# Local attention: residual state kept in the shifted form alone, and a new order of the pieces

## The diff under test

The state is kept only in tiles of 257 columns: the upper 64 features in columns 0 to 255, the lower 64 in columns 1 to 256, which is the shifted form with one column more. `halves` gives the two views; every update is two instructions of 64 partitions. The tile `y1`, the write of `y` and their semaphores are gone. Four pieces get a beat of their own inside: the second step of the norm (`rexp`), the subtraction of the maximum (`less`), the reciprocal (`rsum`) and the mask's multiply ahead of the scores (`mask`). All beats have new values.

```diff
@@ -621,24 +621,26 @@
 WINDOW_BEATS = {
-    "period": 53.94, "lag": 19.17, "qk0": -0.85, "turn0": 5.8, "square0": 1.07, "rnorm0": 3.08, "turned0": 8.64, "ss0": 2.32,
...
-    "hat1": 5.88, "cos1": 7.53, "rot1": 9.41, "sin1": 5.84, "qk2": 4.39, "turn2": 12.19, "square2": 6.99, "rnorm2": 7.79,
...
-    "cos6": 20.15, "sin6": 18.21, "qk7": 16.36, "turn7": 24.54, "square7": 19.34, "rnorm7": 20.72, "turned7": 26.52, "ss7": 21.12,
-    "hat7": 22.59, "cos7": -0.74, "rot7": 24.29, "sin7": 20.17, "score0": 10.58, "p_turn0": 17.88, "av0": 19.24, "exp0": 17.29,
...
-    "exp1": 18.98, "p_copy1": 25.19, "o_copy1": 27.71, "max1": 18.71, "sum1": 20.25, "norm1": 18.78, "score2": 19.78, "p_turn2": 26.73,
-    "av2": 29.36, "exp2": 26.19, "p_copy2": 30.24, "o_copy2": 35.3, "max2": 23.21, "sum2": 27.17, "norm2": 27.64, "score3": 24.79,
-    "p_turn3": 29.85, "av3": 34.03, "exp3": 31.19, "p_copy3": 33.17, "o_copy3": 37.23, "max3": 30.6, "sum3": 32.47, "norm3": 30.86,
...
-    "v_copy3": 12.16, "out0": 32.02, "out1": 37.22, "ffn": 40.65, "centre": 40.62, "y1": 44.72, "ln_square": 43.48, "var": 42.26,
...
+    "period": 54.38, "lag": 19.17, "qk0": -1.3, "turn0": 4.96, "square0": 0.69, "rnorm0": 4.03, "rexp0": -4.13, "turned0": 8.88,
+    "ss0": 3.55, "hat0": 4.49, "cos0": 5.87, "sin0": 5.29, "qk1": 0.65, "turn1": 7.87, "square1": 4.48, "rnorm1": 5.98, "rexp1": 0.1,
+    "turned1": 11.06, "ss1": 4.65, "hat1": 7.86, "cos1": 8.28, "rot1": 10.01, "sin1": 9.82, "qk2": 3.06, "turn2": 10.55, "square2": 7.15,
+    "rnorm2": 8.42, "rexp2": -16.09, "turned2": 15.83, "ss2": 7.91, "hat2": 9.01, "cos2": 11.8, "sin2": 11.96, "qk3": 4.95,
+    "turn3": 14.16, "square3": 8.85, "rnorm3": 9.39, "rexp3": -11.27, "turned3": 16.51, "ss3": 9.81, "hat3": 10.92, "cos3": 16.9,
+    "rot3": 12.24, "sin3": 13.62, "qk4": 7.08, "turn4": 17.85, "square4": 10.09, "rnorm4": 13.99, "rexp4": 2.3, "turned4": 17.86,
+    "ss4": 12.36, "hat4": 12.88, "cos4": 17.25, "sin4": 14.35, "qk5": 9.09, "turn5": 19.85, "square5": 15.12, "rnorm5": 3.39,
+    "rexp5": 2.98, "turned5": 21.45, "ss5": 13.74, "hat5": 17.6, "cos5": 17.65, "rot5": 20.14, "sin5": 16.46, "qk6": 14.95,
+    "turn6": 20.72, "square6": 16.8, "rnorm6": 8.38, "rexp6": -6.41, "turned6": 24.14, "ss6": 18.32, "hat6": 18.86, "cos6": 20.53,
+    "sin6": 18.88, "qk7": 17.44, "turn7": 23.79, "square7": 17.44, "rnorm7": 23.17, "rexp7": 6.69, "turned7": 26.95, "ss7": 20.97,
+    "hat7": 23.14, "cos7": -8.73, "rot7": 23.82, "sin7": 24.43, "mask0": 10, "score0": 4.32, "p_turn0": 17.57, "av0": 19.85,
+    "exp0": 16.28, "p_copy0": 18.37, "o_copy0": 23.4, "max0": 14.91, "less0": 8.92, "sum0": 17.61, "rsum0": 6.51, "norm0": 15.32,
+    "mask1": 13.76, "score1": 15.5, "p_turn1": 22.14, "av1": 24.05, "exp1": 17.61, "p_copy1": 25.13, "o_copy1": 29.14, "max1": 18.47,
+    "less1": 12.21, "sum1": 21.13, "rsum1": 9.73, "norm1": 21.89, "mask2": 19.83, "score2": 20.07, "p_turn2": 26.94, "av2": 28.59,
+    "exp2": 26.34, "p_copy2": 29.81, "o_copy2": 35.78, "max2": 23.77, "less2": 12.04, "sum2": 28.07, "rsum2": 16.93, "norm2": 29.43,
+    "mask3": 22.48, "score3": 25.98, "p_turn3": 30.74, "av3": 35.19, "exp3": 31.28, "p_copy3": 34.6, "o_copy3": 36.36, "max3": 31.33,
+    "less3": 23.25, "sum3": 31.97, "rsum3": 9.98, "norm3": 33.11, "values0": 2.43, "v_copy0": 4.75, "values1": 3.77, "v_copy1": 7.6,
+    "values2": 5.97, "v_copy2": 9.77, "values3": 8.04, "v_copy3": 13.96, "out0": 32.78, "out1": 38.08, "ffn": 41.84, "centre": 40.37,
+    "ln_square": 44.13, "var": 42.64, "rstd": 46.2, "ln_norm": 48, "up": 47.44, "gelu": 51.31, "y2": 55.25, "gated0": 52.45,
+    "gated1": 16.47, "gated2": 45.68, "down0": 50.08, "down1": 51.41, "down2": 40.99, "table": 1.46, "move": -10.99,
 }
@@ -713,6 +715,7 @@
         PARTS, UNITS = 4 * CH, 2 * CH
+        HALVES = slice(0, 64), slice(64, 128)
         UP = (2, 3, 0)
@@ -721,7 +724,7 @@
                 self.z, self.B = z, g.bank[4 * z:4 * z + 4]
-                self.y, self.ysh = g.y_all[:, T * z:T * z + T], sb("ysh", [128, T])
+                self.ysh = sb("ysh", [128, T + 1])
@@ -733,7 +736,7 @@
                 self.pr, self.mx, self.den = sb("pr", [128, 2, 8, 64]), sb("mx", [128, 2, 8]), sb("den", [128, 2, 8])
-                self.y1, self.xs = sb("y1", [128, T]), sb("xs", [128, T])
+                self.xs = sb("xs", [128, T + 1])
                 self.qk, self.squared, self.ssum = done("qk", PARTS), done("squared", PARTS), done("ssum", PARTS)
@@ -744,14 +747,18 @@
                 self.av, self.o_copied, self.out = done("av", UNITS), done("o_copied", UNITS), done("out", CH)
-                self.shifted, self.y1_done, self.centre = done("shifted"), done("y1_done"), done("centre")
+                self.shifted, self.centre = done("shifted"), done("centre")
                 self.square, self.var, self.ln_log, self.rstd = done("square"), done("var"), done("ln_log"), done("rstd")
...
                 self.up, self.gelu, self.gated, self.down = done("up", 3), done("gelu", 3), done("gated", 3), done("down")
-                self.ysh_done, self.y2_done = done("ysh_done"), done("y2_done")
+                self.y_done = done("y_done")
...
                 return B["period"] * l + B["lag"] * self.z + b
+
+            def halves(self, tile):
+
+                return tile[0:64, 0:T], tile[64:128, 1:T + 1]
@@ -764,9 +771,9 @@
                     e.wait_ge(*w.of(l))
-                    e.wait_ge(*self.ysh_done.of(l))
+                    e.wait_ge(*self.y_done.of(l))
                 if n == 1 and l:
-                    e.wait_ge(*self.y2_done.of(l - 1))
+                    e.wait_ge(*self.y_done.of(l))
                 if n >= 2:
@@ -787,17 +794,18 @@
                         e.wait_ge(*w.of(l))
-                        e.wait_ge(*self.ysh_done.of(l))
+                        e.wait_ge(*self.y_done.of(l))
                     f = 2 * INNER + 512 * hf
...
                 bank = self.B[(3, 3, 0, 1)[u]]
+                yield self.beat(l, B[f"mask{u}"])
+                e.wait_ge(*(self.v_copied.of(l, 3), self.less.of(l, 0), self.hatted.of(l, 6), self.hatted.of(l, 7))[u])
+                e.matmul(bank[:, :], ident16[:, :], wmask16[:, t, :, :].rearrange("p h k -> p (h k)"), start=True, stop=False)
                 yield self.beat(l, B[f"score{u}"])
                 e.wait_ge(*self.turned.of(l, 2 * u + 1))
-                e.wait_ge(*(self.v_copied.of(l, 3), self.less.of(l, 0), self.hatted.of(l, 6), self.hatted.of(l, 7))[u])
-                e.matmul(bank[:, :], ident16[:, :], wmask16[:, t, :, :].rearrange("p h k -> p (h k)"), start=True, stop=False)
                 for y in range(4):
@@ -841,13 +849,12 @@
                 e.wait_ge(*self.shifted.of(l))
-                e.matmul(self.B[1][:, 0:T], g.centred[:, :], self.xs[:, :], start=True, stop=True).then_inc(self.centre.sem, 1)
+                e.matmul(self.B[1][:, 0:T], g.centred[:, :], self.xs[:, 0:T], start=True, stop=True).then_inc(self.centre.sem, 1)
                 yield self.beat(l, B["var"])
...
                 e.wait_ge(*self.affine.of(l))
-                e.wait_ge(*self.y1_done.of(l))
                 for j, (f0, fn) in enumerate(DI_CHUNKS):
@@ -874,6 +881,7 @@
                 e.activation(rn, self.ss[:, n % 2, :], ACT.Ln, bias=g.tiny[:, :]).then_inc(self.log.sem, 1)
+                yield self.beat(l, B[f"rexp{n}"])
                 e.wait_ge(*self.log.of(l, n))
@@ -971,6 +979,7 @@
                 e.tensor_reduce(mx, sc, AX.X, ALU.max).then_inc(self.max.sem, 1)
+                yield self.beat(l, B[f"less{u}"])
                 e.wait_ge(*self.max.of(l, u))
@@ -978,6 +987,7 @@
                 e.tensor_reduce(den, pr, AX.X, ALU.add).then_inc(self.sum.sem, 1)
+                yield self.beat(l, B[f"rsum{u}"])
                 e.wait_ge(*self.sum.of(l, u))
@@ -985,10 +995,10 @@
                 e.wait_ge(*self.out.of(l, 1))
-                e.tensor_tensor(self.xs[0:64, :], self.B[0][0:64, 0:T], self.y[0:64, :], ALU.add)
-                e.tensor_tensor(self.xs[64:128, 1:T], self.B[0][64:128, 0:T - 1], self.y[64:128, 0:T - 1], ALU.add).then_inc(self.shifted.sem, 1)
-                yield self.beat(l, B["y1"])
-                e.tensor_tensor(self.y1[:, :], self.B[0][:, 0:T], self.y, ALU.add).then_inc(self.y1_done.sem, 1)
+                e.wait_ge(*self.y_done.of(l))
+                for r, to, of in zip(HALVES, self.halves(self.xs), self.halves(self.ysh)):
+                    m = e.tensor_tensor(to, self.B[0][r, 0:T], of, ALU.add)
+                m.then_inc(self.shifted.sem, 1)
                 yield self.beat(l, B["ln_norm"])
@@ -1001,12 +1011,9 @@
                 e.wait_ge(*self.down.of(l))
-                b2, down = cols[:, 2:3], self.B[1]
-                if l < DEPTH - 1:
-                    e.scalar_tensor_tensor(self.ysh[0:64, :], down[0:64, 0:T], b2[0:64, :], self.y1[0:64, :], ALU.add, ALU.add)
-                    e.scalar_tensor_tensor(self.ysh[64:128, 1:T], down[64:128, 0:T - 1], b2[64:128, :], self.y1[64:128, 0:T - 1],
```

(20 more changed lines are left out.)

## The program it belongs to

```python
def shift_tokens(t):
    a, s = jnp.split(t, 2, -1)
    s = jnp.pad(s, ((0, 0), (1, 0), (0, 0)))[:, :-1]
    return jnp.concatenate([a, s], -1)
...
for i in range(DEPTH):   # 6
    x = attn_layer(shift_tokens(x), Wqkv[i], q_scale[i], k_scale[i], Wo[i]) + x
    x = ffn_layer(shift_tokens(x), ln_g[i], ln_b[i], W1[i], b1[i], W2[i], b2[i]) + x
return x
```

## Baseline

| what | value |
|---|---|
| time, median of 3 runs | 798.28 us (795.15 to 799.32) |
| the profiled execution | 795.42 us, span of its slowest core 793.6 us |
| PE busy | 695.0 us (88%) |
| DVE busy | 574.8 us (72%) |
| ACT busy | 527.4 us (66%) |
| POOL busy | 398.8 us (50%) |
| first and last projection of local attention | start at 59.1 and 477.9 us |

### One profiled run, no edit

How to read it: one execution, slowest core, us unless ns; L and a number is a source line. 1 busy time by engine, 2 the same in 40 slices (tenths; PEclk the granted TensorE clock), 3 DMA queues, 4 the chain that set the end, 5 groups by cost and what they waited for, 6 DMA issues and landing times. The chain is left out here.

```text
span 793.6 us, 19721 instructions; the slowest of 8 cores (785.3 to 793.6 us)
## 1 busy us (share of the span) xinstructions
PE 695.0 (88%) x7717; PEld 493.2 (62%) x7765; DVE 574.8 (72%) x1174; ACT 527.4 (66%) x1167; POOL 398.8 (50%) x517
## 2 busy tenths in 40 slices
PE   6878999899989898998999899668899886999973
PEld 4763677577667765775676667446666663455751
DVE  3558996898799679969996997245489448687165
ACT  3325877787778678777877788459388458576632
POOL 2606874585568457836864675069440097212000
PEclk9798999999999999999999999877999597799997
DMA  7402010114014110501050110030200010500000
GB/s 226 151 14 69 2 49 2 48 43 149 1 49 121 70 43 7 189 3 47 2 189 2 48 50 2 5 103 2 87 1 2 0 57 17 116 18 7 8 2 13
DMA packets 19405, 39.91 MB, mean 50 GB/s; under 512 B 6888, under 2 KB 13032, under 8 KB 17136
## 3 DMA queue, kind: packets, MB, share of 16 engines
q1 hardware_dynamic: 19312, 38.64, 16.8%
HBM read 24.21 MB, written 0.26 MB: 31 GB/s over the span
## 5 line engine op out<-in xcount | busy, mean ns | idle before, releaser
L1026 POOL TENSOR_TENSOR wb_work<-wb_work,wb_tab 128x256 f32<-128x256 f32 x192 | 163.1, 873 | 49.1 <-DVE wb_work L952 48.4
L773 PE MATMUL bank<-wb_w_qkv,wb_ysh 128*128 128x512 f32 x192 | 100.8, 613 | 3.7 <-DVE wb_ysh L1096 3.6
L1031 POOL TENSOR_TENSOR wb_work<-wb_work 128x512 f32<-128x512 f32 x48 | 61.2, 1274 | 49.4 <-DVE wb_work L960 47.6
L1037 POOL TENSOR_TENSOR wb_pr<-wb_pr,wb_den 128x512 f32<-128x512 f32 x48 | 54.2, 1130 | 54.4 <-DVE wb_den L982 54.4
L952 DVE SCALAR_TENSOR_TENSOR wb_work<-wb_rn,bank 128x512 f32<-128x512 f32 x96 | 65.5, 682 | 11.1 <-ACT wb_rn L878 10.5
L946 DVE TENSOR_REDUCE wb_ss<-wb_work 128x8 f32<-128x512 f32 x96 | 64.5, 677 | 11.1 <-ACT wb_work L872 11.1
L960 DVE TENSOR_TENSOR wb_work<-wb_work,wb_tab 128x512 f32<-128x512 f32 x96 | 72.3, 753 | 0.4
L807 PE MATMUL bank<-wb_kt,wb_qt 64*32 64x64 f32 x3072 | 53.5, 219 | 21.6 <-ACT wb_kt L886 12.7
L872 ACT ACTIVATE wb_work<-bank 128x512 f32<-128x512 f32 x96 | 56.3, 593 | 22.8 <-PE bank L773 22.0
L909 ACT ACTIVATE wb_pt<-bank 64x512 f32<-64x512 f32 x96 | 56.7, 591 | 14.4 <-PE bank L815 13.5
L779 PE MATMUL bank<-ident,wb_work 128*128 128x128 f32 x384 | 61.3, 283 | 3.1 <-DVE wb_work L965 3.0
(11 more groups left out here) (461 smaller groups left out, 1682.0 us busy)
## 6 DMA issues: line engine op xcount, KB each, us to landing
wb_w_qkv<-in_L_ffn_Wqkv SPq DMA_DIRECT2D x6, 1536.0 KB, 9.4
wb_vs<-wb_v SPq DMA_DIRECT2D x12, 768.0 KB, 5.2
wb_w_o<-in_wb_wo SPq DMA_DIRECT2D x6, 512.0 KB, 9.8
sk_operands<-sk_PQ SPq DMA_DIRECT2D x4, 512.0 KB, 7.4
wb_w<-in_L_ffn_W SPq DMA_DIRECT2D x6, 341.0 KB, 10.0
wb_vs<-wb_v SPq DMA_DIRECT2D x12, 128.0 KB, 5.6
wb_w<-in_wb_w SPq DMA_DIRECT2D x6, 192.0 KB, 10.0
nh_k_heads<-nh_k SPq DMA_DIRECT2D x56, 16.0 KB, 1.8
```

The costliest lines, as they stand in the source:

```text
L773: e.matmul(self.B[n % 2][:, :], self.ysh[:, 128 * t:128 * t + 128], w.w_qkv[:, l % 2, f:f + 512], start=True, stop=True).then_inc(self.qk. ...
L1026: a = e.tensor_tensor(rb[:, :, o:o + 32], hat[:, :, s:s + 32], tab[:, l % 2, 2 * j + 1, t:t + 1, o:o + 32].to_broadcast([128, 8, 32]), ALU ...
L1031: e.tensor_tensor(ra, ra, rb, ALU.add).then_inc(self.rotated[0].sem, 1)
```

## Forecast, written ahead of the run

The prediction took TensorE to bound the kernel where the change acts. From 798.3 us it took 1 us for removed writes and 2.8 us for masks ahead of waits, the new order counting zero: 794.5 us, range 782 to 804.

## Measured

Slower: a run takes 0.57% more time than it did.

The changed kernel takes 801.65 us (median of 10 runs, 799.88 to 804.01) against 797.78 us before (median of 10, 795.15 to 799.33): ratio 1.0057, 95% interval 1.0041 to 1.0074. It is slower by about 3.9 us of the medians. Some executions of every kernel come out slower, with some cores at a lower granted clock; all medians, means over runs and ratios here leave those out. A ratio and its interval need not be exactly the quotient of two medians.

A forecast was written before the change was run, and what follows sets the result against it.

The forecast's parts named there:

- the change takes no work from TensorE, only waits: In local attention, where TensorE was taken as the bound: the change would only remove TensorE waits, not work.
- TensorE bounds local attention: In two local attention stretches TensorE is busy 52.81 of 55 us and 51.32, against 45.53 and 46.17 of VectorE.
- 1 us from the writes that go: Two VectorE writes of 412 and 483 ns go, about 12 times each (10.7 us), mostly covered; gain put at 1 us.
- 2.8 us from the masks ahead of the waits: Before scores, a mask multiply ahead of the key-copy wait hides itself: 0.25 us for each of 11 waits, 2.8 us gained.
- The count of 11 waits: TensorE was taken to wait for the key copy before scores 11 times, 12.7 us in all.
- The new order nets to zero: Later score1 and score3 should shorten the key wait, later sin1 may make new waits; net taken as zero.
- The path to the other side: Later sin, rotation and score pieces stall TensorE 0.8 us per layer and sequence, twelve times: 804 us; slower by over 0.5%: 0.22.

## Afterwards

### Why the prediction was wrong

The prediction was 794.5 us in a range of 782 to 804, that is 0.5% faster; measured was 801.65 us, 0.57% slower than before (interval 0.41 to 0.74%). The direction was wrong; that the time lies within a range 22 us wide says little. Of the miss of 7.2 us, 3.8 are gains that did not come, and the rest is a loss that no term stood for. The main cause of the measured outcome is the end of the sixth layer. With only this end put back, the changed kernel stood at 1.0011 (0.9991 to 1.0031) of the kernel before; with this end alone, the kernel before went to 1.0076 (1.0043 to 1.0109).

- **The step that failed: "the change takes no work from TensorE, only waits", with a sum that counted only waits that go.** It left out what the change adds at the end of the stage. It let the write of the whole state go twelve times, once for each layer and sequence; but in the sixth layer it was all that the kernel before wrote behind the last matmul, and there it does not go but becomes two. Before, the last layer wrote the whole state with one instruction of 128 partitions (0.48 us) and each sequence's final sum was one more (0.75 us for both); the changed kernel needs two updates (0.98 us) and four sums (1.74 us), all of them behind the last matmul, while TensorE waits. TensorE's gap grew from 1.74 to 3.34 us on every core. That is 1.6 us of the 3.9. Here the change doubles the instructions, and one on half of the partitions takes the time of one on all. The rows that the prediction used end at 503 us; on the core that they are from the last matmul of the stage ended at 512.4 us, so its end was not among them.
- **The long gap was charged again, by the clock.** No term stood for it either. From the first matmul of the next stage, the rest of the program took 281.2 us on average in kernels with the new end (22 cores, 84.8 us of it at the low clock level, 1.2 GHz), 279.1 us in kernels with the old (32 cores, 79.8 us), and 278.5 us (8 cores, 76.7 us) when the changed kernel's gap was filled with multiplies whose result nobody reads. The cores spread from 276.4 to 284.2 us; in the one profile of the changed kernel the mean was 279.9 us and in that of the kernel before 278.8. The spans of all cores in all runs say the same: from the kernel with only the end put back (790.9 us) to the changed one (794.0 us) it is 3.1 us, 1.5 more than the gap; the new end alone adds 4.4 us, 2.8 more than the gap; and with the gap filled the mean fell to 793.2 us although the gap was 1.26 us longer. So the cost beyond the gap is 1.5 to 2.8 us, not better known than that; with the 1.6 us of the gap it is about the size of the slowdown. The spans hold stalls ahead of the gap too; what lies behind the gap alone is 1.6 to 2.1 us in the profiles, with the more low level the longer (correlation 0.85 over 62 cores). It is not the first low stretch that costs. Behind the long gap it began 1.5 to 4.8 us after the last matmul on all eight cores of the changed kernel, and on one of them the next stage's first 16 matmul records took 6.38 us of TensorE instead of 3.81; but that core made it up, with 277.5 us to the end against 279.1. Why more low level comes later is open. The Trainium skill, page "TensorE: Matmul & The Clock Gate", section "What's actually happening", says that the gate has two states, 1.2 and 2.4 GHz, set by how busy the array has lately been, and that its phase is not tied to the kernel's start. The trace agrees: behind the gap only these two levels were granted on any core, and cores of one run met the low level at 1.5 or at 4.8 us behind the same gap.
- **"TensorE bounds local attention": right**, and more strictly than was used. On a core without stalls it waited 10.9 us in 363 us of steady layers (97% full).
- **"1 us from the writes that go": zero.** With the shifted state alone and the old order TensorE's waits stayed at 8.9, 1.7 and 0.3 us in five layers, and a layer at 72.5 us. Even VectorE kept little: in five steady layers of the changed kernel 8.9 us of writes were gone, but the rotation's add grew from 29.4 to 33.2 us (734 to 829 ns each; 32.9 us with the new order alone) and the norm's affine step from 4.8 to 6.9 us (476 to 693 ns).
- **"2.8 us from the masks ahead of the waits": zero.** With only the mask's multiply moved ahead the ratio was 1.0005 (0.9983 to 1.0027). The price of one was near: the wait for keys became 0.2 us shorter each time, against 0.25 estimated. The error was to take a shorter wait for a shorter layer. TensorE's waits in five layers were 8.9 + 1.7 + 0.3 us before and 8.0 + 1.4 + 1.3 + 0.2 us after (one stall without a cause left out), 10.9 both times, and the 0.3 us saved in one part of the layer came back in the other. The count of 11 waits was also wrong: it comes from a core whose trace lacks the records of the mask's multiply; a core that has them shows five such waits in five layers.
- **"The new order nets to zero": right within the noise.** With the order alone the ratio was 1.0010 (0.9989 to 1.0032), and a layer without stalls took 72.6 us instead of 72.5; over all cores the two kernels with the new order and the old end lie 0.9 us above the kernel before (790.8 and 790.9 us against 789.9). In five steady layers of the changed kernel waits for keys fell from 8.9 to 5.4 us, and those for softmax's norm (1.7 to 2.7), for the new state (0 to 2.1), for the rotated keys (0 to 1.4) and for the values (0.3 to 0.9) took it back.
- **The path to the other side** named in the prediction, late rotation and score pieces that stall TensorE 0.8 us for each layer and sequence, was not the one: the wait for the rotated keys was 1.4 us in five layers. That its time, 804 us, came near is luck.

What stays open: many cores also carry stalls of 1 to 5.6 us in which TensorE waits for nothing that the profile shows. They come on other cores and in other layers in every kernel here, before included, and no run isolated them. The time is that of the slowest core, so they weigh more in it than in the means above. Nor is it known why the shifted state with the old order costs more than its end: 1.0113 (1.0069 to 1.0157) on 3 runs, with a mean span 3.3 us above that of the new end alone.

### What to carry to other kernels

When a state is kept in one layout only, look at its last use first: what was hidden in every layer stands uncovered behind the last matmul, and halves of the partitions cost as much as the whole. Let the rows that you read reach over that end. Ask too which of the work there has to stand there: two of the four sums belonged to the sequence that was done 16 us earlier (no run moved them). An idle gap of TensorE can cost more than its length: here 1.6 us of gap, and 1.5 to 2.8 us behind it. In a pipeline that is 97% full, a shorter wait was worth nothing, as the length of the whole layer did not fall; compare the period, not the wait.

### What was not expected of the hardware

- A VectorE instruction on 64 partitions took as long as one on 128, with 256 columns each (483 and 483 ns for the update, 416 and 412 ns for the add).
- The same affine instruction (128x256 float32) took 476 ns before, 693 ns in the changed kernel, 651 ns with the shifted state and the old order, and 474 ns with the new order alone. So it goes with the shifted state and not with the order; which neighbour slows it was not isolated.
- Five float32 multiplies of 128x512 behind each other took 4.46 us, 0.89 us each. The profile shows each as two records of 0.59 us that overlap: neither one record nor the sum of both is the rate.
- A TensorE gap of 3.34 us instead of 1.74 went with some 5 us more at the low clock level over the 280 us behind it (84.8 against 79.8 us, 22 and 32 cores).
